# Row and column attention over a 96x96 image: x in ten slots, q and k kept by column, y by groups of four rows

## The diff under test

Chunks of x arrive in ten slots (five in arrivals, one in qk_line, four in the end of qk until column unit 20), and are asked for six units ahead instead of five. q and k are kept column by column, so that the scores of columns read q where it was written, and only k is staged; for rows ScalarE gathers both. y lies in groups of four rows with the four pixels of a column side by side; the copy of x that is added at the end and the output have this order in DRAM, and the last reordering is done on the host. In a unit of the column stage the eight matmuls with x_hi come first, then the four with x_lo. On ScalarE the order within a unit changes.

```diff
@@ load_x and slots
+        x_slots = ([arrivals[:, s * UP:(s + 1) * UP] for s in range(SLOTS - 1)] + [qk_line[:, :]]
+                   + [qk[:, (COLS - TAIL + s) * UP:(COLS - TAIL + s + 1) * UP] for s in range(TAIL)])
...
-                if t >= 1:
-                    before = t - 1 if t > EARLY + 1 else 0
-                    sp.wait_ge(*x_split(before, k))
-                sp.dma_start(x_in[:, k, :], x_col_blocks[:, k, t * UP:(t + 1) * UP]).then_inc(x_arrived[k], 16)
+                n = chunk(t, k)
+                if chunk_before[n] >= 0:
+                    sp.wait_ge(*x_split(*chunk_at(chunk_before[n])))
+                sp.dma_start(x_slots[x_slot[n]], x_col_blocks[:, k, t * UP:(t + 1) * UP])\
+                  .then_inc(x_arrived[x_slot[n]], 16)
...
@@ TensorE
+            def project_hi(t, k):
+                if t >= 2 and k == 0:
+                    pe.wait_ge(qk_out, t - 1)
+                for n, w in enumerate([wqk_hi, wqk_lo]):
...
+                    mm = pe.matmul(qk_ps[t % 2], w[:, k, :], x_hi[:, k, :], start=(k == 0 and n == 0), stop=False)
+                mm.then_inc(x_hi_used, 1)
+            def project_lo(t, k):
+                pe.wait_ge(*x_split(t, k))
+                pe.matmul(qk_ps[t % 2], wqk_hi[:, k, :], x_lo[:, k, :], start=False, stop=(k == KT - 1))\
+                  .then_inc(proj_done, 1)
...
                 if t + 3 < COLS:
-                    project(t + 3)
+                    for k in range(KT):
+                        project_hi(t + 3, k)
+                    for k in range(KT):
+                        project_lo(t + 3, k)
@@ ScalarE
-                act.activation(by_columns(qk[:, :], t), qk_ps[t % 2].rearrange("p (w h) -> p w h", h=H), ACT.Identity,
-                               bias=bqk_col).then_inc(qk_out, 1)
+                act.activation(qk[:, t * UP:(t + 1) * UP], qk_ps[t % 2], ACT.Identity, bias=bqk_col).then_inc(qk_out, 1)
...
-                act.copy(y_column(line), y_tile(line)).then_inc(odd_y_out, 1)
+                act.copy(y_column(line), y_by_group(line)).then_inc(odd_y_out, 1)
...
-                act.copy(k_line[0:CQK, :], qk[CQK:P, group(g)]).then_inc(row_staged, 1)
+                act.copy(qk_line[:, :].rearrange("p (j w) -> p j w", w=W), by_rows(qk[:, :], g))
+                act.copy(k_line[0:CQK, :].rearrange("p (j w) -> p j w", w=W), by_rows(qk[CQK:P, :], g))\
+                   .then_inc(row_staged, 1)
...
+                    take_column(t * LINES - 1)
+                    exps(t + 2)
+                    if t + 3 < COLS:
+                        take_qk(t + 3)
+                    if t + 4 < COLS:
+                        split_x(t + 4, 0)
+                    take_column(t * LINES + 1)
+                    for k in range(1, KT):
+                        if t + 4 < COLS:
+                            split_x(t + 4, k)
@@ VectorE
-                dve.tensor_copy(qk_line[:, :].rearrange("p (w h) -> p w h", h=H), by_columns(qk[:, :], t))
-                dve.tensor_copy(k_line[0:CQK, :].rearrange("p (w h) -> p w h", h=H), by_columns(qk[CQK:P, :], t))\
-                   .then_inc(column_staged, 1)
+                dve.tensor_copy(k_line[0:CQK, :], qk[CQK:P, t * UP:(t + 1) * UP]).then_inc(column_staged, 1)
...
-                row = y[:, :, row_pixels(line - W, 1)]
+                row = y_row(line - W)
                 dve.tensor_tensor(row, y_tile(line), row, ALU.add).then_inc(y_out, 1)
...
-                if t < COLS - 3:
+                if t < 2:
                     stage_column(t + 3)
                 take_column(t * LINES if t >= 1 else 2)
+                if 2 <= t < COLS - 3:
+                    stage_column(t + 3)
                 divide(t + 2)
```

More of the change, by code:

```diff
@@ L22, with build @@
 P = 128
-def build(nc, x, x_cols, x_pix, wqk_t, bqk, wv_t, bv, gamma, out):
-    C, H, W = x.shape
+def build(nc, x_cols, x_pix, x_grp, wqk_t, bqk, wv_t, bv, gamma, out):
+    C, W, H = x_cols.shape
     CQK = wqk_t.shape[1] // 2
@@ L36, in build @@
     TURNED = 5
-    AHEAD = 5
+    AHEAD = 6
     EARLY = 3
@@ L41, in build @@
     HALF = P // 2
+    SLOTS = 6
+    TAIL = 4
     TERMS = 3
     assert H == W and 2 * CQK == P and C % P == 0 and W % LINES == 0 and UP <= 512 and LINES == KT == 4
-    x_blocks = x.rearrange("(k p) h w -> p k (h w)", p=P)
+    x_blocks = x_grp.rearrange("(k p) g w j -> p k (g w j)", p=P)
     x_col_blocks = x_cols.rearrange("(k p) w h -> p k (w h)", p=P)
-    out_blocks = out.rearrange("(k p) h w -> p k (h w)", p=P)
+    out_blocks = out.rearrange("(k p) g w j -> p k (g w j)", p=P)
     wv_tiles = wv_t.rearrange("(k p) c -> p k c", p=P)
@@ L66, in build @@
             arrivals = sb("arrivals", [P, KT * C], F32, columns_only)
-            qk_line = sb("qk_line", [P, UP], F32, columns_only)
             probs_turned_odd = sb("probs_turned_odd", [L, LINES, L], F32, columns_only)
             probs_odd = sb("probs_odd", [L, LINES, L], F32, columns_only)
+            x_turned_last = sb("x_turned_last", [L, C], F32, columns_only)
         wv_hi = sb("wv_hi", [P, KT, C], F32R)
@@ L73, in build @@
         y_lo = sb("y_lo", [P, KT, UP], F32R)
-        sb("beyond_columns", [P, KT * C + 3 * UP - 2 * KT * UP])
-        x_in = arrivals[:, 0:KT * UP].rearrange("p (k n) -> p k n", k=KT)
-        wqk_raw = arrivals[:, KT * UP:KT * (UP + P)].rearrange("p (k c) -> p k c", k=KT)
+        sb("beyond_columns", [P, KT * C + 2 * UP + C - 2 * KT * UP])
         wv_raw = arrivals[:, :].rearrange("p (k c) -> p k c", k=KT)
@@ L85, in build @@
         qk = sb("qk", [P, PIX])
+        wqk_raw = y[:, 0, (EARLY + 1) * UP:(EARLY + 1) * UP + KT * P].rearrange("p (k c) -> p k c", k=KT)
         x_early = [None] + [y[:, :, t * UP:(t + 1) * UP] for t in range(1, EARLY + 1)]
         k_line = sb("k_line", [P, UP])
-        x_turned = sb("x_turned", [L, TURNED, C])
+        qk_line = sb("qk_line", [P, UP])
+        x_turned = sb("x_turned", [L, TURNED - 1, C])
         probs_even = sb("probs_even", [L, LINES, L])
@@ L97, in build, with chunk, chunk_at @@
             small[0:L, 2 + 2 * KT + LINES * n:2 + 2 * KT + LINES * (n + 1)] for n in range(3)]
+        def chunk(t, k):
+            return (t if t == 0 else t - EARLY) * KT + k
+        def chunk_at(n):
+            return (0 if n < KT else n // KT + EARLY), n % KT
+        x_slots = ([arrivals[:, s * UP:(s + 1) * UP] for s in range(SLOTS - 1)] + [qk_line[:, :]]
+                   + [qk[:, (COLS - TAIL + s) * UP:(COLS - TAIL + s + 1) * UP] for s in range(TAIL)])
+        x_slot, chunk_before = [], []
+        filled = [-1] * len(x_slots)
+        for n in range((COLS - EARLY) * KT):
+            free = range(len(x_slots)) if chunk_at(n)[0] <= COLS - TAIL else range(SLOTS)
+            s = min(free, key=lambda s: filled[s])
+            x_slot.append(s)
+            chunk_before.append(filled[s])
+            filled[s] = n
         v_ps = [ps("v_ps%d" % m) for m in range(KT)]
@@ L121, in line_before, with turned_slot, turned_line_before, turned_fills @@
             return next((n for n in range(line - 1, -1, -1) if y_bank[n] is y_bank[line]), None)
+        def turned_slot(line):
+            return line % TURNED if line < W + 2 * LINES else line % (TURNED - 1)
+        def turned_line_before(line):
+            return next((n for n in range(line - 1, -1, -1) if turned_slot(n) == turned_slot(line)), None)
+        def turned_fills(line):
+            return sum(turned_slot(n) == turned_slot(line) for n in range(line + 1))
+        def x_turned_of(line):
+            return x_turned_last[:, :] if turned_slot(line) == TURNED - 1 else x_turned[:, turned_slot(line), :]
         def y_tile(line):
             return y_bank[line][:, 0:KT * L].rearrange("p (k g) -> p k g", k=KT)
+        def y_by_group(line):
+            return y_bank[line][:, 0:KT * L].rearrange("p (k g j) -> p k g j", k=KT, j=LINES)
         wqk_in, small_in = sem("wqk_in"), sem("small_in")
         wv_in = [sem("wv_in%d" % k) for k in range(KT)]
-        x_arrived = [sem("x_arrived%d" % k) for k in range(KT)]
+        x_arrived = [sem("x_arrived%d" % s) for s in range(SLOTS + TAIL)]
         x_early_in = [None] + [[sem("x_early_in%d_%d" % (t, k)) for k in range(KT)] for t in range(1, EARLY + 1)]
@@ L133, in build @@
         out_stored = sem("out_stored")
-        proj_done, scores_done, mix_done = sem("proj_done"), sem("scores_done"), sem("mix_done")
+        x_hi_used, proj_done = sem("x_hi_used"), sem("proj_done")
+        scores_done, mix_done = sem("scores_done"), sem("mix_done")
         y_used, v_done = sem("y_used"), sem("v_done")
@@ L165, in x_split, with x_of, y_row, by_rows @@
             return x_lo_done, (t - FIRST) * KT + k + 1
[L167 to L171, removed]
+        def x_of(t, k):
+            return x_early[t][:, k, :] if 1 <= t <= EARLY else x_slots[x_slot[chunk(t, k)]]
         def group(g):
-            return row_pixels(g * LINES, LINES)
+            return slice(g * UP, (g + 1) * UP)
         def y_column(line):
```

(100 more changed lines are left out.)

## The program it belongs to

```python
q = jnp.einsum('bchw,oc->bohw', x, wq) + bq[None, :, None, None]     # 64 channels
k = jnp.einsum('bchw,oc->bohw', x, wk) + bk[None, :, None, None]     # 64 channels
v = jnp.einsum('bchw,oc->bohw', x, wv) + bv[None, :, None, None]     # 512 channels
att_h = softmax(jnp.einsum('bchw,bcgw->bwhg', q, k))                 # along each column
out_h = jnp.einsum('bcgw,bwhg->bchw', v, att_h)
att_w = softmax(jnp.einsum('bchw,bchg->bhwg', q, k))                 # along each row
out_w = jnp.einsum('bchg,bhwg->bchw', v, att_w)
return gamma[0] * (out_h + out_w) + x
```

## The kernel as it stood

| what | value |
|---|---|
| time, median of 2 runs | 535.6 us (535.33 to 535.87) |
| the profiled execution, its own time | 535.66 us |
| its span on the slowest core | 533.8 us |
| TensorE busy | 466.9 us (87%) |
| VectorE busy | 365.0 us (68%) |
| ScalarE busy | 230.4 us (43%) |
| GpSimd busy | 196.5 us (37%) |
| mean DMA rate | 181 GB/s |

### One profiled run, no edit

The page is one execution under the profiler, slowest core; times in us unless marked ns, Lnnn a source line. Parts: engine busy times, 40 slices in busy tenths (PEclk is TensorE's granted clock), DMA queues, the critical chain, the costliest instruction groups (busy, mean ns, idle before and its releaser), DMA issues.

```text
span 533.8 us, 12555 instructions; the slowest of 8 cores (514.0 to 533.8 us)
## 1 busy us (share of the span) xinstructions
PE 466.9 (87%) x4896; PEld 441.0 (83%) x4896; DVE 365.0 (68%) x875; ACT 230.4 (43%) x677; POOL 196.5 (37%) x197
## 2 busy tenths in 40 slices
PE   4797588767877886869899999999999999999997
PEld 3587578657866776759799999999999999999997
DVE  4768568767867686896566777777666677777633
ACT  4557456745656564663143222323333322333210
POOL 0635253525453542524223333333333333333331
PEclk9868787879779987797999999999999999999999
DMA  7846766786669653752676566666666566666645
GB/s 186 218 119 154 188 168 161 173 214 163 154 159 238 174 141 102 202 162 75 194 219 181 181 198 200 184 213 205 202 214 184 178 199 196 186 210 204 197 161 177
DMA packets 62683, 96.51 MB, mean 181 GB/s; under 512 B 6304, under 2 KB 43680, under 8 KB 62624
## 3 DMA queue, kind: packets, MB, share of 16 engines
q1 hardware_dynamic: 62624, 95.71, 63.6%
HBM read 76.81 MB, written 18.87 MB: 179 GB/s over the span
## 4 chain that ended last, share of the span: by engine, by line
PE 71%; DMA 13%; DVE 6%; SPq 4%; ACT 3%; issue 2%; DVEq 0%; ACTq 0%
PE v_ps L324 38%; PE y_ps L307 16%; DMA arrivals<-x_cols 10%; PE y_ps L278 8%; PE score_bank L295 6%; PE v_ps L307 3%; ACT qk L391 2%; SPq L205 2%; SPq L193 1%; DVE probs_turned_even L513 1%; ACT probs_odd L418 1%; DMA x_turned<-x_pix 1%; DMA small<-gamma 1%; DMA y<-x 1%; DVE probs_turned_odd L513 1%
## 5 line engine op out<-in xcount | busy, mean ns | idle before, releaser
L611 POOL TENSOR_TENSOR y_lo<-y,y_hi 128x384 fp32r<-128x384 f32 x96 | 96.6, 1008 | 186.3 <-ACT y_hi L431 183.8
L324 PE MATMUL v_ps<-y_hi,wv_hi 128*128 128x384 f32 x384 | 133.2, 347 | 2.1 <-DVE y L538 2.1
L324 PE MATMUL v_ps<-y_lo,wv_hi 128*128 128x384 f32 x384 | 129.1, 336 | 0.0
L324 PE MATMUL v_ps<-y_hi,wv_lo 128*128 128x384 f32 x384 | 128.6, 335 | 0.0
L431 ACT CAST y_hi<-y 128x384 fp32r<-128x384 f32 x96 | 48.9, 513 | 165.7 <-PE v_ps L324 162.1
L603 POOL TENSOR_TENSOR x_lo<-arrivals,x_hi 128x384 fp32r<-128x384 f32 x80 | 79.5, 1008 | 102.5 <-ACT x_hi L387 102.5
L513 DVE STREAM_TRANSPOSE probs_turned_even<-probs_even 32x128 f32<-32x128 f32 x315 | 94.5, 300 | 3.9
L307 PEld LDWEIGHTS y_ps<-probs_turned_even,x_turned 96*64 96x64 f32 x1856 | 81.0, 141 | 15.0 <-issue 12.8
L307 PE MATMUL y_ps<-probs_turned_even,x_turned 96*64 96x96 f32 x1856 | 88.2, 254 | 5.1 <-DVE y L531 3.7
L531 DVE TENSOR_TENSOR y<-y_ps,y 128x384 f32<-128x384 f32 x96 | 53.3, 558 | 44.4 <-PE y_ps L307 37.4
L324 PEld LDWEIGHTS v_ps<-y_hi,wv_hi 128*128 128x128 f32 x384 | 72.2, 188 | 5.3 <-DVE y L538 2.4
(11 more groups left out here) (54 smaller groups left out, 629.1 us busy)
## 6 DMA issues: line engine op xcount, KB each, us to landing
x_turned<-x_pix SPq DMA_DIRECT2D x192, 192.0 KB, 3.8
y<-x SPq DMA_DIRECT2D x24, 768.0 KB, 5.2
out<-y SPq DMA_DIRECT2D x46, 384.0 KB, 2.9
arrivals<-x_cols SPq DMA_DIRECT2D x84, 192.0 KB, 4.6
y<-x_cols SPq DMA_DIRECT2D x12, 192.0 KB, 6.8
arrivals<-wv_t SPq DMA_DIRECT2D x4, 256.0 KB, 5.9
out<-y SPq DMA_DIRECT2D x4, 192.0 KB, 1.9
arrivals<-wqk_t SPq DMA_DIRECT2D x1, 256.0 KB, 3.7
```

Source lines behind the costliest of these rows:

```text
L324: mm = pe.matmul(v_ps[m][:, 0:UP], w[:, k, m * P:(m + 1) * P], ys[:, k, :], start=(k == 0 and n == 0), stop=(k == KT - 1 and n == TERMS - 1))
L611: pool.tensor_tensor(y_lo[:, k, :], y[:, k, group(g)], y_hi[:, k, :].bitcast(F32), ALU.subtract)\
```

## On the chip

Change in run time: +8.7%.

| kernel | time (us) | ratio to the kernel before, 95% interval |
|---|---|---|
| before | 536.3 (median of 10 runs) | 1 |
| after | 588.1 (median of 11 runs) | 1.087 (1.073 to 1.101) |

The change made the kernel 8.7% slower. The profiled execution of after took 590.28 us, and its span is 588.4 us, on core 3; the other cores took 562.8 to 580.3 us. The kernels' slowest cores are compared, core 0 before and core 3 after.

What follows compares the result with a forecast made beforehand. The prediction took rows as TensorE-bound and columns, once the x wait went, as bound by a mixture of in-order engine waits above VectorE and DMA floors: 535.6 - 30 (columns) + 2 (rows), about 507 us, range 490 to 527.

Steps and rivals of the forecast that it cites:

- Nothing saved in the rows, and 2 us added there: Row stage: TensorE-bound, busy 230.85 of 234 us, so no saving; strided ScalarE copies and row adds cost 2 us.
- x_turned still has five slots: Column stage, way to the slower side: x_turned loads land late, unit stays 9 us, kernel 538 us; chance of slower 0.03.
- the wait for x goes: Column stage: with ten slots and loads six units ahead, 5.6 to 5.7 us of waiting per two units should go.
- A column unit of 7.6 us, 30 us saved in all: Column stage: a unit falls to 7.6 us, saving 1.35 us in each of 22 units, 30 us.
- The column copies of VectorE were to lose 0.2 us each: Column stage: VectorE's two column copies each lose an estimated 0.2 us, as y's new order has runs of four.
- VectorE was to come to 5.5 us a unit: Column stage: VectorE's work falls from 6.5 to about 5.5 us a unit, without the qk_line copy and with cheaper copies.
- The DMA floor of 6.4 us a unit: Column stage, second floor: 1.57 MB a unit takes 6.4 us at about 245 GB/s, extrapolated from 165 GB/s at 0.67 busy.
- The prediction's rival: Column stage: a wait for x_turned replaces that for x, unit stays 9 us, kernel 538 us; chance of slower 0.03.
- the stated sum: Whole kernel: 535.6 us less 30 in the columns plus 2 in the rows, about 507 us.

## Review

### Why the prediction was wrong

A gain of 5.3% was forecast (507 us), with a chance of 3% for slower; the kernel became 8.7% slower, at 588.1 us.

**The main cause of the outcome** is a load that the change put behind a later wait in SyncE's queue, which issues the loads one after another. The fifth slot of x_turned, the lines of x that TensorE mixes, was moved to memory of the column stage, so the row stage has four; the last line fetched in each group then waits for the first mix of the next group, and the load of the x that is added to the result (the load of y below), next in the same queue, waits with it, so that its 6.3 us to landing stand on the chain of waits. A row group takes 16.7 us on average instead of 12.05, and the row stage 391.2 us instead of 286.7. With that load issued ahead of the line and nothing else altered, the changed kernel took 492.5 us. With the slot rule alone put into the kernel before, that took 630.5 us, and with the rule and the other order of issues 536.9 us. The Trainium skill, "DMA: Bandwidth & Descriptors", section "Anatomy of one DMA — SWDGE (gpsimd) path", says that DMA engines do not wait on semaphores and that any such wait happens on the issuing sequencer before dispatch. The trace agrees for these loads of SyncE: its queue issued nothing from 404.96 us on, the line's issue began at 412.56 us, 0.02 us behind the end of the mix that it waited for, and the load of y followed 0.39 us later.

**Nothing saved in the rows, and 2 us added there: the step that failed.** The rows were taken to be safe since TensorE was busy 230.85 of 234 us. That shows that no other engine or load came last there, and not by how little. On core 3, which is the slowest of after, the load of y was issued before at 406.57 us, 5.2 us ahead of the group's mixes at 411.72, and landed in some 6.4 us, at 413.0; the next group's first matmul came at 416.72, and the add of 0.6 us that it waits for had to come ahead of it. So the load had 3.1 us to spare. (On core 0, the slowest of before, it landed in 5.1 us and had 4.4 to spare.) In after it is issued 1.3 us behind the start of the first mix (412.95 against 411.64), 6.5 us later in the group than before, and takes as long to land, 6.3 us. That is some 3 us more than it had to spare, and TensorE stands still for 3.0 to 3.1 us, with 1.7 us of lower clock behind it.

The nearness could be seen. In the first row group of before, where the load of y also went out behind a mix, it stood on the chain once, and TensorE waited 2.1 us for the add behind it:

```profile
254.34 0.83 PE y_ps L307 x16
...
255.19 0.31 SPq L205
...
255.55 5.31 DMA y<-x
```

The prediction priced the row stage by the durations of ScalarE's copies and VectorE's adds, at 2 us. In a group of 12.05 us these cost nothing; what was left of the loss with the load issued ahead, 8.0 us, lay in the first two groups. It did not follow the order of SyncE's queue through the row stage.

**"x_turned still has five slots" holds for the columns and is false for nearly all the rows.** The prediction named a wait that goes through x_turned's slots as the way to the slower side, but put it in the column stage and counted five slots. In the row stage there are four, by one line of the diff. The right resource was in view, in the wrong stage and at too low a price: 538 us for the whole kernel.

**That the wait for x goes was right.** In the stretch from 60 to 160 us, ScalarE's waits for x_cols fell from 24.0 us to 1.7. Its share in the gain was smaller than assumed. With x back in four slots, in the changed kernel with its row stage put right, the time rose from 492.5 to 509.0 us, by 16.5 us; the saving of 30 us had been argued mainly from this wait.

**A column unit of 7.6 us, 30 us saved in all: too little.** A unit took 6.6 us (ten takes of qk behind the one at 42.18, to 108.25), and the columns ended 49.9 us earlier. Before, two units took 17.75 us (half of 133.16 to 168.66), not 17.9, which takes 1.7 us off the 30. The 7.6 us rested on the assumption that waits among three in-order engines keep a unit well above the work of the busiest one. The measured unit is 0.4 us above VectorE's work of 6.2 us, and 0.2 us above the 6.4 us that DMA was given. Three terms of the sum can be checked:

- The column copies of VectorE were to lose 0.2 us each. The groups of before (40 to 280 us) and of after (60 to 220 us) by line:

```profile
L522 DVE COPY y<-y_ps 128x384 f32<-128x384 f32 x23 | 20.3, 883 | 0.1
L399 ACT COPY y<-v_ps 128x384 f32<-128x384 f32 x23 | 21.1, 919 | 2.6 <-PE v_ps L307 2.6
```

```profile
L581 DVE COPY y<-y_ps 128x384 f32<-128x384 f32 x19 | 10.6, 558 | 0.6
L448 ACT COPY y<-v_ps 128x384 f32<-128x384 f32 x20 | 9.6, 478 | 10.6 <-PE v_ps L352 10.6
```

  These copies lost 0.3 us each on VectorE and 0.4 us on ScalarE. On VectorE writes in runs of four 4-byte elements took 558 ns, where single elements 384 bytes apart had taken 883. That is as long as a row add of the same size with contiguous writes took before (558 ns).
- VectorE was to come to 5.5 us a unit. It was busy 93.91 of 100 us at 6.6 us a unit, so 6.2 us. Some 0.8 us of it come from one operation, the division of the softmax (last section).
- TensorE's clock was left out of the sum. Before, the granted clock was 0.80 between 60 and 160 us, and a unit's projection behind a long idle time ran at the lower of the two levels, 1.2 GHz: its 12 matmuls took 3.64 us at 154.90 us, after TensorE had waited 3.77 us, against 2.28 us (162.27 to 164.55) for those after a wait of 0.26 us. After, the clock was 1.00, and the projection's matmuls took 336 to 361 ns each on average, where they had taken some 520 at the lower level. That is some 1.4 us in each two units, or about 15 us in 22 units, an estimate from these two rows. It was not isolated, as it came with the shorter waits.

**The DMA floor of 6.4 us a unit held as a bound.** At 0.95 busy the core moved 235 GB/s between 60 and 160 us, which fits the 245 GB/s that 165 GB/s at 0.67 had been extrapolated to, and TensorE's largest waits there were those for x_turned, 3.5 us. In the changed kernel with its load of y issued ahead DMA was 0.99 busy in that stretch, and they were 6.8 us. The prediction's rival, a wait for x_turned in the place of the one for x, was thus there, but did not keep the unit at 9 us.

**Luck.** With the load of y issued ahead the kernel's 492.5 us lie inside the stated range of 490 to 527 us, but not by the stated sum: in that run the columns gained 47.9 us instead of 30 (first value matmul at 199.2 against 247.1) and the rows lost 8.0 instead of 2.

### What to carry to other kernels

A semaphore wait in a DMA-issuing queue holds every issue behind it, so where a buffer loses a slot, write out for each stage which instruction the wait now names and what stands behind it in the queue. A stage in which one engine is 99% busy (230.85 of 234 us here) is not thereby safe: ask how many microseconds each of its loads lands ahead of its use, and what moves them. And a change that gains in one stage and loses in another shows as one number; the time at which the next stage's first instruction starts separates the two at once.

### What the runs showed of the hardware

VectorE's division, a tensor_tensor with two SBUF inputs of 96x384, took 554 ns before in this stretch and 1,346 ns in the changed kernel with its load of y issued first (60 to 160 us):

```profile
L561 DVE TENSOR_TENSOR probs_odd<-probs_odd,small 96x384 f32<-96x384 f32 x8 | 10.8, 1346 | 0.3
```

The timeline of that run shows when: start, us, engine, line, operation.

```profile
93.00 0.56 DVE L581 COPY y<-y_ps 128x384 f32<-128x384 f32 x1
...
94.27 3.26 POOL L665 TENSOR_TENSOR x_lo<-arrivals,x_hi 128x384 fp32r<-128x384 f32 x3 [0.39 <-ACT x_hi L437]
94.33 1.34 DVE L561 TENSOR_TENSOR probs_odd<-probs_odd,small 96x384 f32<-96x384 f32 x1
95.60 0.54 DVE L581 COPY y<-v_ps 128x384 f32<-128x384 f32 x1
```

It ran in the middle of GpSimd's subtraction of two SBUF tensors, which lengthened too: three in a row took 3.26 us, where one alone takes 1.00. The copy from PSUM beside the same subtraction kept its 0.54 us. The trace of before had two such divisions as well, beside GpSimd's tensor_tensor at 228.27 and 234.44 us: they took 1.47 and 1.23 us, where the others took 0.55 to 0.58. The Trainium skill's "GPSIMD Engine Reference", section "1. Specifications", says that GpSimd shares its SBUF interfaces with VectorE and contends with VectorE's instructions that have two SBUF inputs; the trace agrees, at 0.8 us a unit. No run isolated it.
